# Perceiver block: key halves kept in one tile and stored together from four buffers, mask converted on 128 partitions

### Which function is being tuned?

```python
KV = (kv @ Wkv + bkv).reshape(Bc, Tk, 2, H, HD).transpose(2, 0, 3, 1, 4)
K, V = (KV[0], KV[1])
attn = jnp.einsum('bhqd,bhkd->bhqk', Q, K) * scale
attn = jnp.where(key_padding_mask[:, None, None, :], -jnp.inf, attn)
attn = jax.nn.softmax(attn, axis=-1)
out = jnp.einsum('bhqk,bhkd->bhqd', attn, V)
```

### What was edited?

The parts k_hi and k_lo become the two planes of one tile k_part, of which there are four; k_f keeps three. One transfer stores both planes of 64 partitions, so that a key tile takes two transfers and not four, with the same bytes in the same places. The mask is loaded, converted and stored as 128 x 128 bytes. The memset of the value tiles covers only the columns that keep the 1.

```diff
-            k_hi = [sb(f"k_hi{i}", [P, 512], F16, sc) for i in range(3)]
-            k_lo = [sb(f"k_lo{i}", [P, 512], F16, sc) for i in range(3)]
+            NKP = 4
+            k_part = [sb(f"k_part{i}", [P, 2, 512], F16, sc) for i in range(NKP)]
...
-            m_u32 = sb("m_u32", [B, S2 // 4], U32, sc)
-            m_16 = sb("m_16", [B, S2], F16, sc)
+            m_u32 = sb("m_u32", [P, B * S2 // 4 // P], U32, sc)
+            m_16 = sb("m_16", [P, B * S2 // P], F16, sc)
...
-            sp.dma_start(m_u32[:, :], a["mask"]).then_inc(s_m8, 16)
+            sp.dma_start(m_u32[:, :], a["mask"].rearrange("b (p n) -> (b p) n", p=P // B)).then_inc(s_m8, 16)
...
-                    for part, src in enumerate((k_hi[job % 3], k_lo[job % 3])):
-                        for g in range(2):
-                            sp.dma_start(k_scr[b, 2 * m + g, part, :, c * 512:(c + 1) * 512],
-                                         src[64 * g:64 * g + 64, :]).then_inc(s_kst[job % 3], 16)
+                    for g in range(2):
+                        sp.dma_start(k_scr[b, 2 * m + g, :, :, c * 512:(c + 1) * 512].rearrange("s f n -> f s n"),
+                                     k_part[job % NKP][64 * g:64 * g + 64, :, :]).then_inc(s_kst[job % NKP], 16)
...
                     if job >= 3:
                         act.wait_ge(s_klo, job - 2)
-                    if job >= 3:
-                        act.wait_ge(s_kst[job % 3], 64 * (job // 3))
+                    if job >= NKP:
+                        act.wait_ge(s_kst[job % NKP], 32 * (job // NKP))
                     act.activation(k_f[job % 3][:, :], bank[4 + job % 2], ACT.Identity, bias=col("bk_x", m),
                                    scale=1.0 / W_SCALE).then_inc(s_kf, 1)
-                    act.activation(k_hi[job % 3][:, :], bank[4 + job % 2], ACT.Identity, bias=col("bk_x", m),
+                    act.activation(k_part[job % NKP][:, 0, :], bank[4 + job % 2], ACT.Identity, bias=col("bk_x", m),
                                    scale=1.0 / W_SCALE).then_inc(s_kf, 1)
...
-                pool.memset(v_st[i][:, :, :, :], 1.0).then_inc(s_vones, 1)
+                pool.memset(v_st[i][:, :, :, :].rearrange("p g c (h d) -> p (g c h) d", d=HV)[:, :, HD:HV], 1.0)\
+                    .then_inc(s_vones, 1)
             pool.wait_ge(s_m8, 16)
             pool.tensor_scalar(m_16[:, :], m_u32[:, :].bitcast(U8), MASKED, None, ALU.mult).then_inc(s_m16, 1)
             pool.wait_ge(s_m16, 1)
             for j in range(H // GH):
-                pool.dma_start(mask_scr.rearrange("(b j) n -> j b n", b=B)[j], m_16[:, :]).then_inc(s_mst, 16)
+                pool.dma_start(mask_scr.rearrange("(b j) (p n) -> j b p n", b=B, p=P // B)[j], m_16[:, :]).then_inc(s_mst, 16)
...
-                    if job >= 3:
-                        pool.wait_ge(s_kst[i], 64 * (job // 3))
-                    pool.tensor_tensor(k_lo[i][:, :], k_f[i][:, :], k_hi[i][:, :], ALU.subtract).then_inc(s_klo, 1)
+                    if job >= NKP:
+                        pool.wait_ge(s_kst[job % NKP], 32 * (job // NKP))
+                    pool.tensor_tensor(k_[:, 1, :], k_f[job % 3][:, :], k_[:, 0, :], ALU.subtract).then_inc(s_klo, 1)
```

More of the change, by code:

```diff
@@ L405, in build @@
         s_klo = sem("k_low_part")
-        s_kst = [sem(f"k_stored{i}") for i in range(3)]
+        s_kst = [sem(f"k_stored{i}") for i in range(NKP)]
         s_vp = sem("v_product")
@@ L692, in context_stored @@
         def context_stored(eng):
-            for i in range(3):
-                eng.wait_ge(s_kst[i], 64 * len(range(i, 2 * len(proj_blocks), 3)))
+            for i in range(NKP):
+                eng.wait_ge(s_kst[i], 32 * len(range(i, 2 * len(proj_blocks), NKP)))
             for i in range(2):
@@ L2454, in _ @@
                     job = 2 * n + m
-                    i = job % 3
+                    k_ = k_part[job % NKP]
                     pool.wait_ge(s_kf, 2 * (job + 1))
-                    if job >= 3:
-                        pool.wait_ge(s_kst[i], 64 * (job // 3))
-                    pool.tensor_tensor(k_lo[i][:, :], k_f[i][:, :], k_hi[i][:, :], ALU.subtract).then_inc(s_klo, 1)
+                    if job >= NKP:
+                        pool.wait_ge(s_kst[job % NKP], 32 * (job // NKP))
+                    pool.tensor_tensor(k_[:, 1, :], k_f[job % 3][:, :], k_[:, 0, :], ALU.subtract).then_inc(s_klo, 1)
             pool.wait_ge(s_x, 2 * T)
```

### Where does the old version spend its time?

The page is one execution under the profiler, slowest core; times in us unless marked ns, Lnnn a source line. Parts: engine busy times, 40 slices in busy tenths (PEclk is TensorE's granted clock), DMA queues, the critical chain, the costliest instruction groups (busy, mean ns, idle before and its releaser), DMA issues.

```text
span 2045.5 us, 34732 instructions
## 1 busy us (share of the span) xinstructions
PE 1712.7 (84%) x13836; PEld 925.7 (45%) x13836; DVE 1341.3 (66%) x2148; ACT 1063.5 (52%) x1898; POOL 284.2 (14%) x248
## 2 busy tenths in 40 slices
PE   6988848788867899974799999999999678986776
PEld 4566635554545788751233333333333333562342
DVE  4223364163054899865999999999991686338556
ACT  3312112665642577611599999999999106212410
POOL 3323032677603000020000000000000000000000
PEclk9989969999878899996799999999999779986878
DMA  8224011777733466427344344353310071035100
GB/s 305 69 76 119 1 42 30 221 227 234 221 117 114 140 226 223 163 52 129 60 72 97 57 83 86 57 95 75 60 43 2 23 89 43 1 65 63 43 0 21
DMA packets 146470, 196.62 MB, mean 96 GB/s; under 512 B 36282, under 2 KB 111692, under 8 KB 142032
## 3 DMA queue, kind: packets, MB, share of 16 engines
q1 hardware_dynamic: 144644, 190.07, 36.2%
q0 software_dynamic: 1664, 4.33, 0.7%
HBM read 143.04 MB, written 51.00 MB: 95 GB/s over the span
## 4 chain that ended last, share of the span: by engine, by line
DVE 43%; PE 35%; SPq 6%; issue 6%; DMA 4%; POOL 3%; ACT 3%; another core or an unknown queue 0%; DVEq 0%; ACTq 0%; POOLq 0%
DVE mx_part L2160 26%; SPq L751 4%; PE pair L1544 3%; DVE mx L2253 3%; DVE w_lo L1981 3%; PE pair L1216 2%; PE bank L1036 2%; DVE hid_lo L2062 2%; PE bank L249 2%; DMA xT<-x_slots 2%; PE bank L1319 2%; PE pair L1378 2%; PE bank L1183 2%; PE bank L1080 2%; PE bank L1434 2%
## 5 line engine op out<-in xcount | busy, mean ns | idle before, releaser
L1710 ACT ACTIVATE pexp_all<-bank 128x512 f32<-128x512 f32 x1024 | 551.8, 596 | 98.1 <-PE bank L1333 84.6
L2160 DVE TENSOR_REDUCE mx_part<-pair 128x2 f32<-128x1024 f32 x512 | 583.0, 1213 | 16.7 <-PE pair L1305 14.4
L1319 PE MATMUL bank<-pexp_all,vst 128*17 128x256 f32 x4096 | 321.4, 386 | 6.0 <-issue 6.0
L1305 PE MATMUL pair<-kst,qs 49*128 49x512 f16 x1024 | 210.0, 407 | 44.8 <-DVE mx_part L2160 28.0
L1333 PE MATMUL bank<-qs,kst 52*128 52x256 f16 x2048 | 203.3, 271 | 0.0
L1305 PEld LDWEIGHTS pair<-kst,qs 49*128 49x128 f16 x1024 | 50.4, 93 | 273.3 <-DVE mx_part L2160 215.0
L1333 PEld LDWEIGHTS bank<-qs,kst 52*128 52x128 f16 x2048 | 120.7, 95 | 57.0 <-ACT pexp_all L1710 18.4
L1720 ACT ACTIVATE pexp_all<-bank 128x512 f32<-128x512 f32 x128 | 67.6, 595 | 123.7 <-PE bank L1441 123.5
L1319 PEld LDWEIGHTS bank<-pexp_all,vst 128*17 128x17 f32 x4096 | 68.6, 95 | 114.7 <-issue 105.3
L1216 PE MATMUL pair<-w_hi,hid_lo 128*128 128x256 f16 x368 | 101.9, 277 | 4.8 <-issue 4.8
L1216 PE MATMUL pair<-w_hi,hid_hi 128*128 128x256 f16 x368 | 102.0, 277 | 4.7 <-issue 2.5
(11 more groups left out here) (313 smaller groups left out, 3062.4 us busy)
## 6 DMA issues: line engine op xcount, KB each, us to landing
w_f<-in_w_all SPq DMA_DIRECT2D x34, 1024.0 KB, 5.7
kst<-k_scr SPq DMA_DIRECT2D x192, 128.0 KB
v_scr<-v_st SPq DMA_DIRECT2D x64, 272.0 KB, 2.6
vst<-v_scr SPq DMA_DIRECT2D x16, 1088.0 KB, 5.4
ctx_sb<-in_ctx SPq DMA_DIRECT2D x16, 1024.0 KB, 4.9
cT<-in_ctxT SPq DMA_DIRECT2D x32, 512.0 KB, 4.5
k_scr<-k_hi SPq DMA_DIRECT2D x128, 64.0 KB, 2.5
k_scr<-k_lo SPq DMA_DIRECT2D x128, 64.0 KB, 2.3
```

What stands on the lines that cost most here:

```text
L1305: last = pe.matmul(pair[n % 2][:, e * 512:(e + 1) * 512], qs[g % NBK][rws, p, qt * P:(qt + 1) * P], kst[g % NBK][rws, p, kb * 512:(kb + 1) ...
L1319: last = pe.matmul(bank[3][32 * h:32 * h + HV, 0:S], vst[g % 2][:, c, h * HV:(h + 1) * HV], unit_exp[n % NUE][:, p * S:(p + 1) * S], start ...
L1710: act.activation(unit_exp[n % NUE], bank[SCORE_BANKS[n % 3]], ACT.Exp, scale=SCALE).then_inc(s_exp, 1)
L2160: dve.tensor_reduce(mx_part[:, :, 2 * p + qt, kb], pair[n % 2][:, :].rearrange("p (e k) -> p e k", e=2), X_AXIS, ALU.max).then_inc(s_mx, 1)
```

### How fast was the old version?

| what | value |
|---|---|
| time, median of 3 (lowest, highest) | 2050.79 us (2049.31, 2050.95) |
| profiled execution: its time, its span | 2047.28 us, 2045.5 us |
| projection loop on the chain of waits: first key product (L1138), first transpose behind the loop (L249) | 345.85 us, 568.27 us |
| busy in 400 to 460 us: PE, ACT, POOL | 49.81, 40.70, 43.65 us |
| granted TensorE clock in 400 to 460 us | 0.94 |
| hardware DMA queue in 340 to 575 us, share of 16 engines | 67.6% |

### What did the forecast say?

SP's nearly full issue queue was taken to set the loop's pace, with PE next and DMA close behind; 10 us from the norm plus 32 us from the loop make 42 us, giving 2009 us, range 1996 to 2025 us.

### What happened to the run time?

Run time went down by 3.0%.

The changed kernel took 1991.75 us, median of 8 runs (1981.94 to 1994.57), against 2051.47 us for the kernel before in the same measurement (8 runs, 2049.31 to 2056.47). The ratio is 0.970, 95% interval 0.9683 to 0.9718: 59.7 us faster, outside the range of the prediction on the fast side. The profiled execution took 1991.56 us, with a span of 1989.8 us, 55.7 us under that of before.

What follows compares the result with a forecast made beforehand.

Steps and rivals of the forecast that it cites:

- The forecast of the mask: Norm ahead of the second layer: mask conversion on 128 partitions takes under 1 us, and the norm ends 10 us earlier.
- the loop's term: Projection loop, 32 blocks: 222.4 us falls to 190 us at 5.95 us per block, a gain of 32 us.
- the next limit: Projection loop: after SP's issue queue, PE limits at 5.21 us per block, 167 us for 32 blocks.
- the allowance of 0.74 us per block: Projection loop: 5.95 us taken per block over PE's 5.21 us, since close limits and granted clock prevent meeting them exactly.
- The granted clock of 0.94: Projection loop: with a granted clock of 0.94, the close PE and DMA limits will not be met exactly.
- DMA at 67.6% of its engines' time: Projection loop: DMA follows PE closely as a limit, 67.6% of 235 us = 159 us against PE's 167 us.
- the fourth tile: Projection loop: the fourth buffer gives each store one more tile's time to land; no separate gain in us given.
- The fear for the other side: Two-plane transfers take twice the issue time, queue stays full, mask's 10 us lost: 2056 us; slower by over 0.2%: 0.02.

Runs made afterwards that it cites:

- the loop's part of the change alone: Changed kernel with the mask on 4 partitions and the full memset put back, keeping merged transfer and four tiles; 1999.88 us against 2050.45, ratio 0.9761.

### Why was the prediction wrong?

**The main cause of the gain.** The kernel became 59.7 us faster, and 47.3 us of the 55.7 us between the two profiled executions lie in the projection loop. SP's issue queue set the pace of this loop. Halving the number of key stores made room in the queue, and a fourth buffer kept the time that a store takes to land from becoming the limit in its place. Before, the queue held 256 key stores at 0.597 us, 64 value stores at 0.458 us and 32 loads at 0.570 us in the median: 200 us, and 14 us more for 352 gaps of 0.04 us. The first loads and the last stores of these lie outside the loop, which took 214.9 us from the first to the last key product. From 336 to 500 us SP waited 3.6 us for anything beyond the first tile, and its issues were 48% of the chain of waits from 346 to 568 us. In the changed kernel it waited 29.5 us beyond the first tile, and the loop took 170.6 us. With the merged stores kept and the queue filled again by loads of 128 bytes, the loop took 201.2 us and the kernel 2021.13 us, where the changed kernel took 1991.75; landings were no slower with them. The Trainium skill, "DMA: Bandwidth & Descriptors", section "Issuing engines are not separate DMA queues", says that the time to initiate a DMA is usually small beside the DMA itself. The trace agrees for one transfer (0.60 us to issue, 2.3 to 2.5 us to land), but the issues are serial and the landings overlap, and here the issues were the limit.

**The forecast of the mask was right in kind, 10 us against 11.8 us in size.** It was read off the trace that DVE's eight norm operations took 12.80 us because POOL was converting the mask on four partitions in that time. With the same conversion on ACT they took 2.67 us, with the conversion on 128 partitions by POOL also 2.67 us. That is shown. The Trainium skill, "SBUF — State Buffer", section "Who interferes with whom", states it as a rule: a DVE tensor_scalar can enter a mode in which it contends with GpSimd, and the one that comes second fully blocks. The trace agrees: POOL's operation started first and took 10.57 us, and of DVE's eight operations one alone took 10.55 us and ended 0.2 us after it. The forecast left out the two memsets: with the conversion on ACT and the full memsets kept, two small DVE operations still took 0.89 and 0.43 us, where each takes 0.17 us with the short memsets, and each ended with a memset. The changed mask and memset alone gave 0.8% (0.53 to 1.07%), 2032.72 us against 2048.57.

**The step that failed is the size of the loop's term.** The forecast took PE's 5.21 us per block as the next limit and then put 5.95 us, a loop of 190 us and a gain of 32 us. By its own measure, from the first key product to the transposes behind the loop, the loop went from 222.4 to 175.2 us: 5.47 us per block, a gain of 47 us. Of these 44.3 us lie between the first and the last key product; the other 3 us are ACT's wait for a store at the last key tile, 3.12 us before, which is gone. The mechanism was right and its size was not. Two reasons were given for the allowance of 0.74 us per block, and neither held:

- The granted clock of 0.94 was taken as a limit that stays. It rose as PE's waits went away. From 350 to 500 us it was 0.95 before and 1.00, all of it at 2.4 GHz, after; the longest key product took 634 ns before and 390 ns after, the median 379 ns in both. With four transfers per tile and four tiles, where PE waited, it was 0.94 in that stretch, and 0.95 with the queue filled by small loads; with the loop's part of the change alone it was 0.99. An allowance for the clock belongs only where PE will still wait.
- DMA at 67.6% of its engines' time was expected to hold the loop back. It rose to 0.92 in that stretch, and a store, now of twice the bytes, took 3.7 us to land and not 2.3 to 2.5, but nothing waited for key stores any more: four tiles gave the time. ACT waited 6.2 us in the whole loop for loads. In the last 12 of the 32 blocks, where DVE's attention is done, PE ran at 5.21 us per block without a stop, at a DMA share of 0.90.

From the first to the last key product the mean block took 5.44 us (170.6 us hold 31 blocks and the 1.9 us from the first to the last product start of one block's keys). What is left over 5.21 us lies almost all in the 17 blocks from 352 to 447.5 us, 5.62 us each on the mean. There the limit is not PE: POOL's subtractions are 52% of the chain of waits from 352 to 447 us and PE's products 4%, a limit that the forecast did not name. From 388 to 447 us the changed kernel had, in the same columns as the windows from 350 to 500 us (PE, PEld, DVE, ACT, POOL, granted clock, DMA share, GB/s):

```profile
388.00:447.00 59.00, 54.44 (x371) 35.39 (x369) 49.24 (x33) 48.04 (x76) 57.05 (x31) 1.00 0.90 287
```

POOL was busy 57.05 of 59 us there, while DVE was busy 49.24 us, and its single subtractions (c_lo) took up to 4.19 us where the median is 2.13. That DVE's attention slows POOL there is argued from these rows and was not tried.

**Said too lightly: the fourth tile.** The forecast called it one more tile's time for the stores to land. It is worth 0.32% alone (2041.75 us against 2048.57: the queue stays full, and ACT waits 43.2 us for loads that stand behind stores), the merged stores alone are worth 1.1% (2023.24 us, ACT still waits 49.0 us for stores), and both together 2.4% (1999.88 us against 2050.45). With three tiles the buffer became the limit as soon as the queue was not: two copies, the subtraction, two issues and a landing of 3.4 us, against three tiles at PE's pace of 2.6 us; landings were 30.7% of the chain of waits.

**The fear for the other side did not come.** The forecast's way to a slower kernel was that a transfer of two planes takes twice the issue time. An issue of both planes of 64 partitions took 0.609 us, one of a single plane 0.597 us.

### What carries over to other kernels?

Add up the issue times of a queue over a stage, gaps included, and compare the sum with the stage: a queue that is full is a limit, although no engine shows it, and its sign is that the issuing engine hardly waits for anything. When such a limit falls, look at what stood just behind it (here the time of a store against the number of buffers) and change both, since either alone gave less than half. Take the pace of the new limit as the trace shows it in its best stretch, and make no allowance for a clock that was low only because of the waits that are taken away. Then look at the engine next in line: here POOL's subtractions kept the loop some 8 us above that pace (175.2 us against 32 blocks of 5.21 us).

### What did the runs show of the hardware?

- The time of an issue on SP's queue goes with the shape of the transfer and not with its bytes: 64 partitions with one row of 1024 bytes each 0.597 us, 64 partitions with two such rows 0.609 us, 32 partitions with two rows 0.437 us, 128 partitions with one row of 2176 bytes 0.46 us, 128 partitions with two rows of 2048 bytes 0.57 to 0.60 us, 4 partitions with 32 bytes 0.30 us in the median, up to 0.53 us. What decides it was not looked into.
- A POOL operation on 4 partitions of 4096 elements took 10.57 us; on 128 partitions of 128 elements 0.66 us. The same 4 x 4096 on ACT took 3.62 us.
- Beside a POOL memset that writes only, DVE's small TENSOR_SCALAR operations were held until the memset ended (0.89 and 0.43 us for 0.17), and two TENSOR_TENSOR operations of the same shape were not (0.17 us).
- The median landing of a key store of 128 KB was 3.7 us at a DMA share of 0.92, and 3.4 us at 0.80 with three buffers. A store of 64 KB took 2.3 to 2.5 us at 0.72, and with four stores per tile of both planes 2.4 to 2.6 us at 0.86. So in these rows most of the step from 2.4 to 3.7 us goes with the size of the store and not with the DMA share.
